# A two-layer graph network on one core: paired node gathers, fed by a backward scan over each segment

**Profiler page.** One profiled execution on the slowest core, in us unless ns is written; L12 is line 12 of the kernel. 1 busy time (PEld: TensorE's weight loads), 2 busy tenths in 40 slices (PEclk: granted clock), 3 DMA queues, 4 the chain that ended last, 5 costly groups with the idle time before them and its releaser, 6 DMA issues. The chain is left out here.

```text
span 1541.3 us, 27715 instructions
## 1 busy us (share of the span) xinstructions
PE 1143.0 (74%) x6088; PEld 737.7 (48%) x6088; DVE 1062.4 (69%) x3345; ACT 492.1 (32%) x1080; POOL 1138.9 (74%) x1188
## 2 busy tenths in 40 slices
PE   5788888799888576776667766767767677776675
PEld 2454554466556355555453333325545445454453
DVE  4798888888777599899995454535655555555554
ACT  1222222122222011010011000115666666666666
POOL 6777777777777577777777777757777777777773
PEclk9899999999999899999995555558999999999997
DMA  8777777789886666666644444444555555555552
GB/s 160 199 207 203 200 206 204 202 215 259 231 222 200 191 163 156 156 152 160 157 128 130 122 127 122 102 108 130 161 156 159 157 155 157 151 158 157 155 152 90
DMA packets 286236, 255.11 MB, mean 166 GB/s; under 512 B 175903, under 2 KB 230072, under 8 KB 286196
## 3 DMA queue, kind: packets, MB, share of 16 engines
q0 software_dynamic: 43840, 76.88, 22.9%
q1 hardware_dynamic: 146028, 74.99, 20.0%
q10 hardware_dynamic: 96328, 102.81, 19.3%
HBM read 151.62 MB, written 102.70 MB: 165 GB/s over the span
## 5 line engine op out<-in xcount | busy, mean ns | idle before, releaser
L653 POOL DMA_INDIRECT item_b<-maxima,index_b x392 | 382.7, 976 | 129.2 <-issue 106.4
L809 POOL DMA_INDIRECT item_n<-maxima,node_index x392 | 375.5, 958 | 130.5 <-issue 118.5
L360 POOL DMA_INDIRECT item<-in_x,index x392 | 379.0, 967 | 122.9 <-issue 118.6
L745 ACT ACTIVATE rows_b<-rows_tb 128x384 f32<-128x384 f32 x98 | 48.0, 490 | 465.4 <-PE rows_tb L683 457.3
L210 DVE TENSOR_TENSOR_SCAN scan_b<-bars,scan_b,messages_b 96x512 f32<-96x512 f32 (+2 forms) x97 | 123.0, 1268 | 90.5 <-PE messages_b L675 90.5
L675 PE MATMUL messages_b<-feat_b,w 128*96 128x512 f32 x196 | 140.5, 807 | 35.3 <-DVE feat_b L718 35.3
L836 PE MATMUL pre<-ident,item_n 128*96 128x128 f32 x392 | 67.7, 299 | 133.4 <-DMA item_n<-maxima,node_index 133.1
L200 DVE SCALAR_TENSOR_TENSOR unused<-iota,src_col,picked 128x196 f32<-128x196 int16 x392 | 140.6, 414 | 36.8 <-PE picked L192 33.3
L667 PE MATMUL item_tb<-ident,item_b 128*96 128x128 f32 x392 | 82.0, 346 | 110.5 <-DMA item_b<-maxima,index_b 110.4
L192 PE MATMUL picked<-high,src_hot 128*128 128x196 bf16 x784 | 154.1, 257 | 6.9 <-DVE src_hot L181 6.6
L667 PEld LDWEIGHTS item_tb<-ident,item_b 128*96 128x96 f32 x392 | 49.1, 153 | 222.2 <-DMA item_b<-maxima,index_b 197.8
(11 more groups left out here) (97 smaller groups left out, 2163.4 us busy)
## 6 DMA issues: line engine op xcount, KB each, us to landing
maxima<-rows ACTq DMA_DIRECT2D x97, 384.0 KB
feat_b<-src_side SPq DMA_DIRECT2D x97, 256.0 KB
src_side<-side ACTq DMA_DIRECT2D x97, 192.0 KB
maxima<-rows_b ACTq DMA_DIRECT2D x97, 192.0 KB
xs<-in_x SPq DMA_DIRECT2D x97, 192.0 KB, 2.6
out<-result ACTq DMA_DIRECT2D x97, 192.0 KB
src_row<-src_rows SPq DMA_DIRECT2D x98, 128.0 KB, 4.0
bars<-barred SPq DMA_DIRECT2D x97, 96.0 KB
```

The source lines that it names most:

```text
L360: p.indirect_dma_start(item[g.slot][0:g.parts, u, 0:D], None, x[:, :], bass.IndirectOffsetOnAxis(ap=index[g.slot][0:g.parts, u:u + 1], axi ...
L653: nc.gpsimd.indirect_dma_start(item[g.slot][0:g.parts, u, :], None, maxima_halves[:, :], bass.IndirectOffsetOnAxis(ap=index[g.slot][0:g.pa ...
L809: nc.gpsimd.indirect_dma_start(item[g.slot][0:g.parts, u, :], None, maxima[:, :], bass.IndirectOffsetOnAxis(ap=node_index[g.slot][0:g.part ...
```

**Old kernel.**

- time, median of 3: 1545.52 us (1538.12 to 1548.4)
- profiled execution: 1542.99 us, its span 1541.3 us
- busy over the span: PE 74%, DVE 69%, ACT 32%, POOL 74%
- gathers of stage 1 (L360, x392): 379.0 us busy, 122.9 us idle before them, nearly all "issue"
- gathers of stage 2 (L653, x392): 382.7 us busy, 129.2 us idle, mostly "issue"
- gathers of the node stage (L809, x392): 375.5 us busy, 130.5 us idle, mostly "issue"
- `hot_rows` on DVE (L181), 560 to 720 us: 20.2 us for 64 instructions
- one-hots on DVE (L485, L488), 100 to 300 us: 27.3 us for 40, 81.1 us for 318
- `scale` on ACT (L979), 1100 to 1500 us: mean 489 ns

**Task.**

```python
def _egnn_conv(x, src, dst, edge_attr, W_msg, W_edge, W_root, b):
    msg = x[src] @ W_msg + edge_attr @ W_edge
    agg = jax.ops.segment_max(msg, dst, num_segments=x.shape[0])
    agg = jnp.where(jnp.isneginf(agg), 0.0, agg)
    return agg + x @ W_root + b
...
c1 = jax.nn.leaky_relu(_egnn_conv(X, src, dst, edge_attr, W1_msg, W1_edge, W1_root, b1))
c2 = jax.nn.leaky_relu(_egnn_conv(c1, src, dst, edge_attr, W2_msg, W2_edge, W2_root, b2))
...
x = _layernorm(x + c2)
```

**Patch.** The node stage gathers two neighbouring nodes with one indirect DMA of two consecutive rows (two a group, where there were four). For that the first edge of a node must hold the segment's maximum, so stages 1 and 2 each run a second, backward scan over the group; segments that cross a group's border are mended at the end of stage 2 by a gather and a scatter. Nodes without an edge are now zeroed by ScalarE (`clear_empty`), and the normalization goes from ScalarE to VectorE. Stage 1 loses the root product, which stage 2 makes instead; the copies of features go to ScalarE, and the order of the lists changes.

```diff
# stage 1, TensorE
                     def body(g):
                         arrive(g)
...
                             pick_rows(pe, Group(g.i, g.j - SPLIT * SLOTS))
+                        products(g)
                         if g.back(1):
                             go_back(g.back(1))
-                        products(g)
# stage 1, VectorE
                     def body(g):
-                        dve.wait_ge(transposed, g.index + 1)
+                        dve.wait_ge(bars_loaded[g.slot], (g.round + 1) * 16)
+                        dve.wait_ge(messages_ready, g.index + 1)
...
-                        v.tensor_copy(feat[g.pair][:, 0:g.width], item_t[g.pair][:, 0:g.width]).then_inc(feat_ready, 1)
+                        running_maximum(g, scan, messages[g.pair]).then_inc(scanned, 1)
                         if not g.late and g.back(HFIRST):
                             one_hots(g.back(HFIRST))
...
                                 pick_columns(dve, m)
                                 hot_rows(dve, m.on(1))
...
-                        running_maximum(g, scan, messages).then_inc(scanned, 1)
+                        dve.wait_ge(scanned, g.index + 1)
+                        running_maximum_back(g, back, scan).then_inc(scanned_back, 1)
# the backward scan
+            def running_maximum_back(g, back, scan):
+                return nc.vector.tensor_tensor_scan(back[g.pair][:, 0:g.width][:, ::-1],
+                                                    bars[:, bass.ds(g.start + 1, g.width)][:, ::-1],
+                                                    scan[g.pair][:, 0:g.width][:, ::-1], BARRED, ALU.add, ALU.max)
# stage 2, TensorE
                         if not g.late:
                             pick_rows(pe, Group(g.i, g.j + LOOKED1 - 1))
                         if g.back(1):
-                            go_back(g.back(1))
-                        products(g)
+                            products(g.back(1))
+                        if g.back(2):
+                            go_back(g.back(2))
# stage 2, VectorE (the leaky ReLU stands ahead)
+                        if g.back(1):
+                            scan_forward(g.back(1))
                         if not g.late:
                             pick_columns(dve, Group(g.i, g.j + LOOKED1 - 1))
                             hot_rows(dve, Group(g.i, g.j + LOOKED1))
+                        if g.back(1):
+                            scan_backward(g.back(1))
# stage 2, GpSimd, behind its groups
+                    pool.wait_ge(patch_ready, 2)
+                    for n in range(4):
+                        pool.wait_ge(rows_stored[n], 16 * len(range(n, GROUPS, 4)))
+                    nc.gpsimd.indirect_dma_start(patch[:, :], None, both[:, :],
+                                                 bass.IndirectOffsetOnAxis(ap=patch_from[:, :], axis=0))\
+                        .then_inc(patched, 16)
+                    pool.wait_ge(patched, 16)
+                    nc.gpsimd.indirect_dma_start(both[:, :], bass.IndirectOffsetOnAxis(ap=patch_to[:, :], axis=0),
+                                                 patch[:, :], None).then_inc(patched, 16)
# node stage, GpSimd
-                    for u in range(U):
+                    for h in range(PAIRS):
                         nc.gpsimd.indirect_dma_start(
-                            item[g.slot][0:g.parts, u, :], None, maxima[:, :],
-                            bass.IndirectOffsetOnAxis(ap=node_index[g.slot][0:g.parts, u:u + 1], axis=0),
+                            item[g.slot][0:g.parts, 2 * h:2 * h + 2, :].rearrange("p u d -> p (u d)"), None, both[:, :],
+                            bass.IndirectOffsetOnAxis(ap=node_index[g.slot][0:g.parts, h:h + 1], axis=0),
                         ).then_inc(gathered[g.slot], 16)
# node stage, TensorE: layer1, ahead of the four transposes of item
-                    pe.wait_ge(gathered[g.slot], (g.round + 1) * 64)
+                    pe.wait_ge(emptied, g.index + 1)
# node stage, ScalarE
+                def clear_empty(g):
+                    act.wait_ge(gathered[g.slot], (g.round + 1) * 16 * PAIRS)
+                    for u in range(U):
+                        last = s.activation(item[g.slot][0:g.parts, u, :], item[g.slot][0:g.parts, u, :], ACT.Copy,
+                                            scale=filled[0:g.parts, bass.ds(g.index, 1), u:u + 1].rearrange("p g u -> p (g u)"))
+                    last.then_inc(emptied, 1)
...
                     bias(g)
                     if g.back(1):
                         scale(g.back(1))
+                    if g.on(1):
+                        clear_empty(g.on(1))
                     if g.back(4):
-                        normalize(g.back(4))
                         store(g.back(4))
```

More of the change, by code:

```diff
@@ L32 @@
 U = 4
+PAIRS = U // 2
 GROUP = P * U
@@ L38 @@
 COLS = GROUPS * U
+CUTS = GROUPS - 1
 HP = 125
@@ L46 @@
 COLS2 = COLS // ROWS2
+NEAR_AFTER = 6
 SLOPE = 0.01
@@ L98, in each_group, with every_group @@
         body(Group(0, j, True))
+def every_group(body, between):
+    for index in range(GROUPS):
+        if index == SPLIT * SLOTS:
+            between()
+        body(Group(index // SLOTS, index % SLOTS, index >= SPLIT * SLOTS))
 def build_gnn(nc, x, src, dst, attr, w1_msg, w1_edge, w1_root, b1, w2_msg, w2_edge, w2_root, b2, out):
@@ L161, in build_gnn @@
             low = sb("low", [P, GROUPS, U], bf16)
-            src_row = [sb(f"src_row{n}", [P, GROUP], bf16) for n in range(SLOTS)]
+            src_row = [sb(f"src_row{n}", [P, GROUP], bf16) for n in range(4)]
             src_hot = sb("src_hot", [P, ROWS2, GROUP], bf16)
@@ L180, in hot_rows @@
                 for k in range(ROWS2):
-                    last = nc.vector.tensor_scalar(src_hot[:, k, :], src_row[m.slot][:, :], row_of[:, k:k + 1],
+                    last = nc.vector.tensor_scalar(src_hot[:, k, :], src_row[m.quad][:, :], row_of[:, k:k + 1],
                                                    None, ALU.is_equal)
@@ L218, in build_gnn @@
                 item = [sb(f"item{n}", [P, U, WIDE]) for n in range(SLOTS)]
-                feat = [sb(f"feat{n}", [P, GROUP]) for n in range(2)]
+                feat = [sb(f"feat{n}", [P, GROUP]) for n in range(4)]
+                attr_in = [sb(f"attr_in{n}", [P, U, DE]) for n in range(SLOTS)]
                 scan = [sb(f"scan{n}", [D, GROUP]) for n in range(2)]
-                side = [sb(f"side{n}", [D, GROUP]) for n in range(2)]
-                rows = [sb(f"rows{n}", [P, U, 2 * D]) for n in range(2)]
+                back = [sb(f"back{n}", [D, GROUP]) for n in range(2)]
+                rows = [sb(f"rows{n}", [P, U, D]) for n in range(2)]
                 item_t = [ps(f"item_t{n}", [P, GROUP]) for n in range(2)]
-                messages = ps("messages", [D, GROUP])
-                roots = ps("roots", [D, GROUP])
+                messages = [ps(f"messages{n}", [D, GROUP]) for n in range(2)]
                 rows_t = ps("rows_t", [P, U, D])
@@ L400, in go_back @@
                         for u in range(U):
-                            last = nc.tensor.transpose(rows_t[0:g.parts, u, :], scan[g.pair][:, u:g.width:U],
+                            last = nc.tensor.transpose(rows_t[0:g.parts, u, :], back[g.pair][:, u:g.width:U],
                                                        ident[0:D, 0:D])
@@ L452, in _ @@
                     v = nc.vector
-                    dve.sem_inc(src_hot_ready, SLOTS)
+                    dve.sem_inc(src_hot_ready, 4)
                     chain(v.memset(dst_prev[0:1, 0:1], -1))
                     v.memset(zeros[:, :], 0.0)
+                    v.memset(bars[:, EDGES:EDGES + 1], 0.0)
                     v.memset(zero[:, :], 0.0).then_inc(made, 1)
-                    for n in range(2):
-                        v.memset(rows[n][:, :, D:2 * D], 0.0).then_inc(halves_cleared, 1)
                     v.memset(ones[:, :], 1.0).then_inc(made, 1)
@@ L547, in finish_counts @@
                         hot_rows(dve, Group(0, 0))
-                    each_group(dve, body, between=finish_counts)
+                    every_group(body, finish_counts)
                 @block.scalar
@@ L567, in _, with place_attr, features @@
                     act.wait_ge(weights_loaded, 16 * 8)
[L569 to L574, removed]
+                    def place_attr(g):
+                        act.wait_ge(attr_loaded[g.slot], (g.round + 1) * 16)
+                        if g.back(SLOTS):
+                            act.wait_ge(transposed, g.index - SLOTS + 1)
+                        s.activation(item[g.slot][0:g.parts, :, D:WIDE], attr_in[g.slot][0:g.parts, :, :], ACT.Copy)\
+                            .then_inc(attr_placed, 1)
+                    def features(g):
+                        act.wait_ge(transposed, g.index + 1)
+                        if g.back(4):
+                            act.wait_ge(messages_ready, g.index - 3)
+                            act.wait_ge(feat_stored[g.quad], g.quad_round * 16)
```

(130 more changed lines are left out.)

222 lines of the change are left out of this document (131 added, 91 removed).

**Outcome.** Run time went up by 21.5%.

The changed kernel takes 1877.02 us (median of 4 runs, 1871.6 to 1880.43) against 1541.82 us before: a ratio of 1.215, 95% interval [1.2105, 1.2193]. The profiled execution has a span of 1878.6 us against 1541.3 us, 337.3 us more.

What follows compares the result with a forecast made beforehand. It took in-order loops across engines, longer than the 5.1 us gathers, to bound the kernel: 1545 + 136 (lookups) + 20 (counting) + 15 (cuts and patch) + 45 (node stage), about 1760 us, range 1660 to 1850.

Steps and rivals of the forecast that it cites:

- the counting stretch: 50 groups of stage 1: scan, one-hots, last count and products in series, 5.5 us a group, +20 us.
- in-order rings longer than the gathers: All three stages: engines tied into loops longer than the gathers' 5.1 us a group; lookups, counting and node stage all lose.
- This step of the prediction: Lookups of stages 1 and 2: pick_rows, products, scan, pick_columns, hot_rows in series, about 6.5 us a group, +136 us over 97.
- The series of lookup and scan: Stages 1 and 2: scan stands ahead of pick_columns and hot_rows on VectorE, its messages behind pick_rows; about 6.5 us a group.
- The ring was as described: Node stage: clear_empty waits behind scale, scale behind second layer, that behind transposes awaiting clear_empty; 5.3 to 5.8 us, say +45 us.
- The other side that the prediction named: Loops overlap, only busy time counts: node stage at ScalarE's 4 us (-100 us), +60 us elsewhere, about 1500 us; faster 0.12.
- the borders of stages: Between stages: cuts and patch, an estimate of +15 us.
- The prediction had put the backward scan at nothing: Lookup stretch of stages 1 and 2: the backward scan hides beside TensorE, so no time was added for it.

**Why the prediction was right in direction and wrong in size.**

The main cause of the slowdown, 1541.8 to 1877.0 us, is that the change closed two rings of waits across the engines, longer than the gathers that paced the kernel before at 5.0 us a group. The first is in stage 2 and goes through a load: the changed kernel keeps the first layer's maxima in an array `near`, and stage 2 reads each group's rows of it back. The second is in the lookups of stages 1 and 2, where products, scan and lookup follow one another. Both were opened by edits that take no work away. Loading the rows of `near` two groups earlier in stage 2 took off 205 us alone. Putting VectorE's lookup ahead of the scans in stages 1 and 2 took off 158 us alone; by the paces some 40 us of that is the counting stretch, where no ring held the gathers and the gathers themselves became shorter. The two together took off 346 us and gave 1530.9 us, 1% less than before, with all the added work (second scan, mending, zeroing of empty nodes) still in place.

Direction: that in-order rings longer than the gathers would cost more than the halved gathers bring was forecast, and held for the lookups; in the node stage it did not. The forecast of 1760 us (1660 to 1850) was still 117 us short, from four terms:

- **The ring through the load of `near` was missing.** The prediction had stage 2's lookup at 6.5 us a group, +1.4 over the gathers for 56 groups, 78 us. It ran at 9.85 us, some 270 us over the gathers. SyncE issues in order, and the load of `near` stands behind a load of `src_row`, the input of `hot_rows`, that waits for a buffer; the change had cut those buffers from eight to four. So the load for a group was issued 0.7 us after VectorE's `hot_rows`, landed 3.3 us later, and held ScalarE's list, in which the next group's bias stands behind it. Stage 2 grew by 292 us; the earlier load alone took 209 us off its span. This step of the prediction, a count of the series on VectorE and TensorE alone, left out the lists of the engine that issues the loads and of the engine that waits for them.
- **The series of lookup and scan was there, near in size, and in part by luck.** In stage 1 it was put at 6.5 us and ran at 6.85, with TensorE's granted clock at 0.83. In one group there, at a granted clock of 0.59, `pick_rows` and the products took 4.2 us up to the scan where 2.65 was put (`pick_rows` is sixteen matmuls, not the eight that were counted), and `pick_columns` with its reads took 1.3 us where 1.7 was put. In stage 2, with `near` loaded earlier, the series ran at 5.8 us with the clock at 1.00. Gathers were stretched there too (1.14 us each where 0.96 stood), and four of them with their issue time also make 5.8 us; but no engine waited for a gather in that stretch, so the series set the pace and the gathers fitted into it.
- **The node stage gained 92 us where it was to lose 45.** The ring was as described: copies that zero the empty nodes, transposes, second layer, `scale`, copies of the next group. But it takes 4.1 us, not 5.3 to 5.8. TensorE's part is 2.17 us, where 3.1 to 3.6 had been read from a single piece of the chain in the kernel before, around which the granted clock was 0.89; ScalarE's four copies are 1.48 us, where 1.7 stood. A single group of a chain is a poor price for a ring. The other side that the prediction named had this stage at ScalarE's 4 us and -100 us; the number came true, though it is the ring that sets it (ScalarE was busy for 79% of the stage and waited 0.8 us a group for TensorE). This error of 137 us went against the others: without it the forecast would have been some 250 us short.
- **Counting and the borders of stages were under-priced.** The counting stretch was put at +20 us, for a series of 5.5 us, and ran at 6.02 us a group against 5.03, +50 us for 50 groups. It was not the series that made this: GpSimd waited for nothing but its own issue, and its gathers took 1.21 us each where they had taken 0.96. The prediction had put the backward scan at nothing, as hidden beside TensorE; it held the gathers that began while it ran (49 of 199 from 60 to 340 us, 1.4 us on average), which is about half of what the gathers grew by. From the last gather of a stage to the first of the next there were 11.0 and 12.4 us before, and 28.9 and 35.0 after: +40 us, where 15 was said.

The rows of the second border, of the changed kernel, show the mending, a gather and a scatter one behind the other (timeline). They lie between the last store of stage 2, at 1433.5 us, and the first gather of the node stage, at 1457.1 us:

```profile
1436.96 2.14 POOL L740 DMA_INDIRECT patch<-both,patch_from  x1 [13.88 <-issue]
1444.77 2.19 POOL L744 DMA_INDIRECT both<-patch,patch_to  x1 [5.67 <-DMA patch<-both,patch_from]
```

With both rings open, the gain of the node stage (93 us) is nearly spent on what remains: stage 1 is 32 us and stage 2 is 43 us longer than before.

**What to carry to other kernels.**

When a change adds a load or a wait, follow every engine's list around the whole ring, the one that only issues DMAs too: a load that stands behind another's buffer wait comes as late as that buffer, and what it was meant to run ahead of then runs behind it. In the two stretches that the rings slowed, no engine was busy for as much as two thirds of the time; where a profile shows that, the view of waits names the ring's members. Moving an issue two groups forward and swapping two blocks of one engine's list took no work away and were together worth 346 us here, more than the change set out to gain (up to 2.5 us a group, 245 us).

**What the runs showed of the hardware.**

TensorE's granted clock fell where a ring made the engine wait. In the lookup of stage 2 it was 0.74 of full speed, a mixture of its two levels of 1.2 and 2.4 GHz, while TensorE stood idle for up to 3.4 us at a time waiting for `hot_rows`; a matmul of the products took 937 ns. With `near` loaded earlier the longest such wait was 1.6 us, the clock 1.00 and the same matmul took 591 ns. The Trainium skill, "TensorE: Matmul & The Clock Gate", section "What's actually happening", says that the gate follows how busy TensorE has lately been, and that its default is the slower level; the two stretches agree, in that the clock was lower where the waits were longer. The ring through `near` was not the longer for it: in one group of it the products were done 2.5 us before the scan that takes them began (858.29 and 860.82 us), and the scan had waited for ScalarE. The clock counts in what is left once that ring is open: 5.8 us a group at 1.00, where 6.85 us had been expected from stage 1 at 0.83. Over 55 groups that is 58 us, about what the gain of 205 us has over the 140 that was expected.

A gather costs GpSimd the same for rows of 384 bytes, 768 bytes or two rows of 768 in a run: medians of 944, 946 and 945 ns, and some 0.3 us of issue. That is why a gather of two rows halves the price. The backward scan took 1.21 us against 1.27 for the forward one; the forward one reads its messages from PSUM and the backward one has both operands in SBUF, so the two differ in more than direction.

A gather that begins while the backward scan runs is held until the scan is over. In the changed kernel 49 gathers began so from 60 to 340 us, early or late in the scan. They took from 1.93 us down to 0.94, which only the five that began in its last 0.2 us reached, and all 49 ended 0.74 to 0.77 us after it. With `near` loaded earlier all 51 that began so in the lookup of stage 2 (700 to 980 us) ended 0.74 to 0.77 us after it, at 1.70 us on average. Of the gathers that began in the forward scan, the 49 there took 0.94 or 0.95 us, and 42 of 48 in the changed kernel 0.94 to 1.06 us; the other six took 1.16 to 1.46 us. Rows of the changed kernel's timeline:

```profile
149.05 1.95 DVE L510 TENSOR_SCALAR cols_hot<-iota,col_code 125x392 bf16<-125x392 int16 x8
149.35 1.77 POOL L385 DMA_INDIRECT item<-in_x,index  x1 [0.30 <-issue]
...
150.91 1.23 DVE L234 TENSOR_TENSOR_SCAN back<-bars,scan 96x512 f32<-96x512 bf16 x1
151.42 1.46 POOL L385 DMA_INDIRECT item<-in_x,index  x1 [0.30 <-issue]
```

And of the kernel with `near` loaded earlier:

```profile
851.28 1.20 DVE L234 TENSOR_TENSOR_SCAN back_b<-bars,scan_b 96x512 f32<-96x512 bf16 x1
...
851.55 1.69 POOL L731 DMA_INDIRECT item_b<-near,index_b  x1 [0.30 <-issue]
```

So VectorE's order sets the price, by where in the scan a gather falls. In the lookup of stage 2 with `near` loaded earlier the mean was 1.14 us; with the lookup ahead of both scans as well, nearly all gathers that met the backward scan began in its last 0.2 us, and the mean was 0.96 us. In the first 100 to 300 us it was 0.96 us before and 1.21 in the changed kernel, 1.20 with `near` loaded earlier alone and 1.00 with the one-hots ahead of both scans alone. The Trainium skill, "SBUF — State Buffer", section "SBUF: two separate sides", says that VectorE in some modes, or with two inputs in SBUF against a GpSimd instruction that reads SBUF, and GpSimd lock each other out of a shared pair of ports for a whole instruction. The backward scan agrees with it, with both inputs in SBUF, and the forward one, with one input in PSUM, for the most part. The one-hots are not settled: of the changed kernel's gathers that began in them (60 to 340 us) 30 of 62 took more than 1.2 us, as the first one shown, and none of 92 with both edits.
